# A selective state space block before a mixture of experts: statistics of x in the opening, x plus its norm by GpSimd, and seven of C's states multiplied by GpSimd

### What does this kernel compute?

```python
def _layernorm(x, axis=-1, eps=1e-05):
    m = jnp.mean(x, axis=axis, keepdims=True)
    v = jnp.var(x, axis=axis, keepdims=True)
    return (x - m) / jnp.sqrt(v + eps)
...
def _L0_attn_ref(x, norm_w, W_in, conv_w, conv_b, W_dt, b_dt, W_B, W_C, A_log, D_param, W_out, residual_scale):
    ...
    var = jnp.mean(x * x, axis=-1, keepdims=True)
    xn = x * jax.lax.rsqrt(var + 1e-06) * norm_w
    proj = xn @ W_in.T
    ...
    def step(h, inp):
        dA_t, dB_t, x_t, C_t, t = inp
        h = h * dA_t + dB_t * x_t[:, :, None]
        nrm = jnp.sqrt(jnp.sum(h * h, axis=(1, 2), keepdims=True))
        fac = jnp.minimum(20.0 / (nrm + 1e-08), 1.0)
        h = jnp.where(t % 10 == 0, h * fac, h)
        y = jnp.einsum('bdn,bn->bd', h, C_t) + D_param * x_t
        return (h, y)
    ...
    return x + scale * x_out
...
x = L0_attn_x
x = x + _L0_attn_ref(_layernorm(x, axis=-1), ...)
x = x + _L0_ffn_ref(_layernorm(x, axis=-1), ...)
```

### Which lines change?

- The loads of x for windows 2 to 8 are issued in the opening as well, into tiles that are still unused there, and VectorE makes the statistics of these windows in the opening and in the first segment, where it made one set per window before. The factors of the norm are made by GpSimd in groups of one, two, three and two windows, each a wider operation. The load of x into xt for each window stays, as the normed x is made from it.
- x plus its norm, for windows 2 to 8, is made by GpSimd in two operations over 512 elements per partition, in the third segment of a window; ScalarE made it in four operations of 128.
- GpSimd multiplies seven states of C (it was six), and VectorE nine (it was ten).
- GpSimd clears yg in the opening, in place of VectorE.

```diff
@@ -58,11 +58,14 @@
     NG = len(GRAN)
     SQROW = 208
 
-    CP0 = 10
+    CP0 = 9
     CGRP = [(0, 6), (6, CP0)]
     NP = NST - CP0
 
     PARTS = 3
+
+    XGRP = [(2, 3), (3, 5), (5, 9)]
+    LGRP = [(1, 2), (2, 4), (4, 7), (7, 9)]
...
         xnT = sb("xnT", [P, B, GRID])
-        bst = sb("bst", [P, TILES, 6])
-        mv = sb("mv", [P, TILES, 2])
-        lnp = sb("lnp", [P, 10, TILES])
+        bst = sb("bst", [P, NWIN, TILES, 6])
+        mv = sb("mv", [P, NWIN, TILES, 2])
+        lnp = sb("lnp", [P, NWIN, 8, TILES])
...
+
+        xe = [z[:, (26 + v) * TILES * P:(27 + v) * TILES * P].rearrange("p (i m) -> p i m", i=TILES) for v in range(4)]
+        xe += [h2b[:], h2T[:], u[:, 1].rearrange("p h c -> p (h c)")[:, 0:TILES * DM].rearrange("p (i m) -> p i m", i=TILES)]
...
@@ -655,6 +666,15 @@
 
             for q in range(2):
                 sp.dma_start(xxr[q * GRID:(q + 1) * GRID, :, :], xq[q, WIN - 3:WIN - 3 + GRID]).then_inc(ld_x1, 16)
+
+            for v in range(2, NWIN):
+                t0 = WIN * v - 3
+                n = min(GRID, T - t0)
+                for q in range(2):
+                    sp.dma_start(xe[v - 2][q * GRID:q * GRID + n, :, :], xq[q, t0:t0 + n]).then_inc(ld_xe[group_of(XGRP, v)], 16)
+                    if n < GRID:
+                        sp.dma_start(xe[v - 2][q * GRID + n:(q + 1) * GRID, :, :],
+                                     xq[q, 0:GRID - n]).then_inc(ld_xe[group_of(XGRP, v)], 16)
...
 
-            a1, nmean = lnp[:, 4, :], lnp[:, 5, :]
-
-            def ln_pool(v, part):
-                if part == 0:
-                    pool.wait_ge(ln_stat, v + 1)
-                    at_least(pool, xx_made, v)
-                    at_least(pool, xn_ready, v)
+            def ln_pool(g, part):
+
+                a, b = LGRP[g]
+                each = lambda t: t.unsqueeze(1).to_broadcast([P, b - a, TILES])
+                twice = lambda t: t.unsqueeze(2).to_broadcast([P, b - a, 2, TILES])
                 n = [2 * part]
 
                 def step(ins):
                     n[0] += 1
                     ins.then_inc(ln_small, 1)
-                    pool.wait_ge(ln_small, LNK * (v - 1) + n[0])
+                    pool.wait_ge(ln_small, LNK * g + n[0])
 
                 if part == 0:
-                    step(pool.tensor_tensor(lnp[:, 6:8, :], mv[:, :, 1].unsqueeze(1).to_broadcast([P, 2, TILES]),
-                                            eps2[:], ALU.add))
-                    step(pool.tensor_tensor(lnp[:, 0, :], lnp[:, 6, :], neghalf_e[:], ALU.pow))
+                    pool.wait_ge(ln_stat, b)
+                    step(pool.tensor_tensor(lnp[:, a:b, 6:8, :], twice(mv[:, a:b, :, 1]),
+                                            eps2[:].unsqueeze(1).to_broadcast([P, b - a, 2, TILES]), ALU.add))
+                    step(pool.tensor_tensor(lnp[:, a:b, 0, :], lnp[:, a:b, 6, :], each(neghalf_e[:]), ALU.pow))
                 elif part == 1:
-                    step(pool.tensor_tensor(lnp[:, 1, :], lnp[:, 7, :], neghalf_e[:], ALU.pow))
-                    step(pool.tensor_tensor(nmean, mv[:, :, 0], minus4[:], ALU.mult))
+                    step(pool.tensor_tensor(lnp[:, a:b, 1, :], lnp[:, a:b, 7, :], each(neghalf_e[:]), ALU.pow))
+                    step(pool.tensor_tensor(lnp[:, a:b, 5, :], mv[:, a:b, :, 0], each(minus4[:]), ALU.mult))
                 else:
-                    step(pool.tensor_tensor(lnp[:, 2:4, :], nmean.unsqueeze(1).to_broadcast([P, 2, TILES]),
-                                            lnp[:, 0:2, :], ALU.mult))
-                    step(pool.tensor_tensor(a1, lnp[:, 0, :], ones4[:], ALU.add))
+                    step(pool.tensor_tensor(lnp[:, a:b, 2:4, :], twice(lnp[:, a:b, 5, :]), lnp[:, a:b, 0:2, :], ALU.mult))
+                    step(pool.tensor_tensor(lnp[:, a:b, 4, :], lnp[:, a:b, 0, :], each(ones4[:]), ALU.add))
...
+
+            def add_norm(v):
+
+                pool.wait_ge(ld_x, 32 * (v - 1))
+                pool.wait_ge(st_xx, 16 * v)
+                each = lambda t: t.unsqueeze(2).to_broadcast([P, TILES, DM])
+                pool.tensor_tensor(xx[:], xt[:], each(lnp[:, v, 4, :]), ALU.mult).then_inc(xx_half, 1)
+                pool.wait_ge(xx_half, v - 1)
+                pool.tensor_tensor(xx[:], xx[:], each(lnp[:, v, 2, :]), ALU.add).then_inc(xx_made, 1)
 
             def make_u(v, hf):
...
@@ -904,6 +931,9 @@
             pool.iota(iota_i[:], [[1, P]], base=0, channel_multiplier=0).then_inc(const_pool, 1)
             pool.iota(sidx[:], [[0, NT]], base=NT, channel_multiplier=NT).then_inc(const_pool, 1)
             for part in range(3):
+                ln_pool(0, part)
+            pool.memset(yg[:], 0.0).then_inc(yg_zero, 1)
+            for part in range(3):
                 ln_pool(1, part)
             split_c(0)
             pool.wait_ge(pre_done, 1 + H)
@@ -922,15 +952,13 @@
                     out_pool(o)
                 if s == 5 and v1 < NWIN:
                     make_u(v1, 1)
-                if v2 < NWIN:
-                    if s == 0 and w > 0:
-                        ln_pool(v2, 0)
-                    if s == 1:
-                        if w == 0:
-                            ln_pool(v2, 0)
-                    if s == 2:
-                        ln_pool(v2, 1)
-                        ln_pool(v2, 2)
+                if S in (1, 2):
+                    ln_pool(2, S)
+                if S == 4:
+                    ln_pool(3, 1)
+                    ln_pool(3, 2)
+                if s == 2 and v2 < NWIN:
+                    add_norm(v2)
                 if s == 3 and v1 < NWIN:
                     split_c(v1)
                 if s == 4 and v1 < NWIN:
@@ -940,6 +968,10 @@
                     if s == 3 and 0 <= o < NWIN - 2:
                         out_pool(o)
                     products(S + 1, [1])
+                    if S == 0:
+                        ln_pool(2, 0)
+                    if S == 2:
+                        ln_pool(3, 0)
                     root(S + 1)
             c_last(NSEG - 1)
             out_pool(NWIN - 1)
@@ -1002,20 +1034,13 @@
 
             def norm_x(v):
 
-                act.wait_ge(ln_small, LNK * v)
+                act.wait_ge(ln_small, LNK * (group_of(LGRP, v) + 1))
+                act.wait_ge(ld_x, 32 * (v - 1))
                 at_least(act, xT_done, v)
                 for i in range(TILES):
-                    ins = act.activation(xnb[:, i, :], xt[:, i, :], ACT.Identity, scale=lnp[:, 1, i:i + 1],
-                                         bias=lnp[:, 3, i:i + 1])
+                    ins = act.activation(xnb[:, i, :], xt[:, i, :], ACT.Identity, scale=lnp[:, v, 1, i:i + 1],
+                                         bias=lnp[:, v, 3, i:i + 1])
                 ins.then_inc(xn_ready, 1)
-
-            def add_norm(v):
-
-                at_least(act, st_xx, 16 * v)
-                for i in range(TILES):
-                    ins = act.activation(xx[:, i, :], xt[:, i, :], ACT.Identity, scale=lnp[:, 4, i:i + 1],
-                                         bias=lnp[:, 2, i:i + 1])
-                ins.then_inc(xx_made, 1)
...
                 if S == 0:
+                    act.wait_ge(ln_stat, 6)
                     steps_tanh(0, 0, 27, 32)
                 decay(NG * S + 3)
...
@@ -1222,8 +1248,6 @@
                         norm_x(v2)
                     if prep:
                         scale_dt(v1)
-                    if ln:
-                        add_norm(v2)
                 elif s == 3:
...
@@ -1274,8 +1298,13 @@
 
             def ln_in(v):
 
-                src, ready, count = ((xt, ld_x0, 64), (xxr, ld_x1, 32), (xt, ld_x, 32 * (v - 1)))[min(v, 2)]
-                ln_stats(v, src, bst, mv, ready, count, stat_step, ln_stat)
+                if v < 2:
+                    src, ready, count = ((xt, ld_x0, 64), (xxr, ld_x1, 32))[v]
+                else:
+                    g = group_of(XGRP, v)
+                    a, b = XGRP[g]
+                    src, ready, count = xe[v - 2], ld_xe[g], 32 * (b - a) + (32 if b == NWIN else 0)
+                ln_stats(v, src, bst[:, v], mv[:, v], ready, count, stat_step, ln_stat)
 
             def norm_x(v):
...
                 dve.wait_ge(y_done, S + 1)
                 dve.wait_ge(sg_made, 2 * (w + 1))
+                if S == 0:
+                    dve.wait_ge(yg_zero, 1)
                 if s == 0:
                     at_least(dve, op_done, w - 1)
...
@@ -1460,10 +1491,12 @@
             dve.wait_ge(const_pool, 2)
             for hf in range(H):
                 dve.tensor_scalar(diag_d[:, hf, :], ident[:], dpar[:, hf:hf + 1], None, ALU.mult).then_inc(rs_s, 1)
+            ln_in(2)
             dve.wait_ge(w_x1, 1)
             dve.wait_ge(w_rest, 1)
             make_xc(0, 0)
-            dve.memset(yg[:], 0.0).then_inc(const_dve, 1)
+            ln_in(3)
+            ln_in(4)
             make_xc(0, 1)
             norm_x(1)
             add_norm(1)
...
```

(44 more changed lines are left out.)

### Where does the old version spend its time?

One profiled execution on the slowest core, in us unless ns is written; L12 is line 12 of the kernel. 1 busy time (PEld: TensorE's weight loads), 2 busy tenths in 40 slices (PEclk: granted clock), 3 DMA queues, 4 the chain that ended last, 5 costly groups with the idle time before them and its releaser, 6 DMA issues.

```text
span 730.0 us, 12812 instructions
## 1 busy us (share of the span) xinstructions
PE 608.0 (83%) x3988; PEld 474.3 (65%) x3988; DVE 579.0 (79%) x918; ACT 581.5 (80%) x1218; POOL 591.3 (81%) x567
## 2 busy tenths in 40 slices
PE   5687989899979988997988999898888794189784
PEld 3345667767757776775766766676767774179774
DVE  5687899899899989989898999889898982843221
ACT  4899989999999999999899999999989731234330
POOL 4487889999999989999898999998798860177775
PEclk9799899999999999998999999999988887579998
DMA  5341423155145424614542272344125202137561
GB/s 159 119 156 39 149 81 116 58 145 160 61 145 145 127 63 126 178 61 143 147 124 66 82 209 70 106 118 150 59 77 178 64 15 66 57 121 210 172 174 60
DMA packets 61735, 83.17 MB, mean 114 GB/s; under 512 B 14998, under 2 KB 47544, under 8 KB 61672
## 3 DMA queue, kind: packets, MB, share of 16 engines
q1 hardware_dynamic: 57896, 76.07, 35.0%
q0 software_dynamic: 2560, 6.08, 2.9%
q10 hardware_dynamic: 1216, 0.27, 0.2%
HBM read 69.81 MB, written 12.80 MB: 113 GB/s over the span
## 4 chain that ended last, share of the span: by engine, by line
ACT 30%; PE 19%; issue 19%; POOL 16%; DVE 12%; DMA 2%; POOLq 0%; SPq 0%; DVEq 0%; ACTq 0%
ACT z L1098 12%; POOL h L855 8%; ACT ps L989 7%; DVE h L1367 7%; PE ps L1725 7%; POOL h L869 4%; PE ps L1617 2%; POOL out_dram L373 2%; PE ps L588 2%; ACT L1059 2%; PE ps L601 1%; ACT dtb L1059 1%; ACT xx L1016 1%; PE ps L1699 1%; ACT L1098 1%
## 5 line engine op out<-in xcount | busy, mean ns | idle before, releaser
L1367 DVE TENSOR_TENSOR_SCAN h<-ps,h 128x902 f32<-128x902 f32 x204 | 320.3, 1609 | 34.1 <-ACT ps L989 24.2
L855 POOL TENSOR_TENSOR h<-u,scr 128x640 f32<-128x640 f32 x208 | 298.1, 1461 | 2.4
L1725 PEld LDWEIGHTS ps<-h,ident 128*128 128x128 f32 x1632 | 238.2, 198 | 23.9 <-issue 20.7
L1725 PE MATMUL ps<-h,ident 128*128 128x160 f32 x1632 | 242.7, 309 | 3.3 <-issue 3.3
L1098 ACT ACTIVATE z<-dtb,asc 128x240 f32<-128x240 f32 x576 | 237.4, 484 | 0.3
L989 ACT ACTIVATE ps<-z 128x820 f32<-128x820 f32 (+1 forms) x208 | 138.2, 689 | 15.7 <-DVE h L1367 8.6
L869 POOL TENSOR_TENSOR h<-h,scr 128x960 f32<-128x960 f32 (+1 forms) x52 | 105.9, 2037 | 1.1 <-DVE h L1383 1.1
L1418 DVE TENSOR_TENSOR h<-h,ps 128x640 f32<-128x640 f32 (+2 forms) x169 | 106.3, 642 | 0.2
L1617 PE MATMUL ps<-xnT,wT 128*128 128x488 f32 x144 | 76.2, 644 | 0.5 <-ACT xnT L974 0.5
L1699 PE MATMUL ps<-sqb,sel 128*8 128x32 f32 x832 | 34.0, 196 | 37.1 <-ACT sqb L999 27.1
L1699 PEld LDWEIGHTS ps<-sqb,sel 128*8 128x8 f32 x832 | 27.6, 92 | 52.6 <-ACT sqb L999 45.0
(11 more groups left out here) (193 smaller groups left out, 821.0 us busy)
## 6 DMA issues: line engine op xcount, KB each, us to landing
scr<-b_d SPq DMA_DIRECT2D x52, 640.0 KB, 4.6
scr<-c_d SPq DMA_DIRECT2D x52, 240.0 KB, 4.7
z<-in_L_ffn_w_dram SPq DMA_DIRECT2D x32, 256.0 KB, 3.3
cdg<-cdg_d SPq DMA_DIRECT2D x52, 93.8 KB, 2.1
xx_d<-xx SPq DMA_DIRECT2D x8, 256.0 KB, 2.0
xxr<-xx_d SPq DMA_DIRECT2D x8, 256.0 KB, 2.8
rows_d<-h2b SPq DMA_DIRECT2D x16, 120.0 KB, 2.0
rows_d<-xxr SPq DMA_DIRECT2D x16, 120.0 KB, 2.2
```

What stands on the lines that cost most here:

```text
L855: pool.tensor_tensor(o.rearrange("p (n b) t -> p n b t", b=B), us.unsqueeze(1).to_broadcast([P, nn, B, SEG]), bb[:, S % RING, n0 * BS:(n0 ...
L1367: dve.tensor_tensor_scan(hs, region(G)[:, 0:(r1 - r0) * SLOT], hs, 0.0, ALU.mult, ALU.add).then_inc(gscan, 1)
L1725: pe.matmul(ps[:, YB, 0:H * BS], ident[:], hr[:, :, n * B:(n + 1) * B, 0:SEG], start=(n == 0), stop=False)
```

### How fast was the old version?

| what | value |
|---|---|
| time, median of 3 | 734.55 us (733.6 to 736.49) |
| time of the profiled execution | 731.72 us |
| its span | 730.0 us |
| busy share: TensorE, VectorE, ScalarE, GpSimd | 83%, 79%, 80%, 81% |
| chain that ended last, by engine | ScalarE 30%, TensorE 19%, issue 19%, GpSimd 16%, VectorE 12% |
| four products of a segment (GpSimd, L855), mean of one | 1461 ns x208 |
| scan (VectorE, L1367), mean of one | 1609 ns x204 |
| tanh of the step (ScalarE, L1098), mean of one | 484 ns x576 |

### What was predicted before the run?

VectorE, ScalarE and GpSimd, nearly equally loaded, were taken as locked together by one exchange per segment. Six windows 1.1 us shorter, window 0 and opening 0.5 us longer, last two unchanged: 7 us less, 727.5 us, between 721 and 736.

### Faster or slower?

New time over old: 1.0118, so slower.

| kernel | median us | ratio to before, 95% interval |
|---|---|---|
| before (10 runs) | 734.08 | |
| changed (8 runs) | 742.82 (739.75 to 746.36) | 1.0118 (1.0091 to 1.0145) |

The change costs 8.7 us. Its profiled execution is one of its longest (746.33 us) and that of the kernel before is shorter than its median, so a difference of the two profiles (spans of 744.6 and 730.0 us) overstates the loss: 14.6 us against 8.7 us of the medians.

The account below looks back on a forecast made before the run.

Parts of the forecast that it names:

- the extra loads fall into idle time: Opening and window 0: the added loads of x use idle time; 0.5 us more there in all.
- the wide factors bring back some 8 us of GpSimd's work: GpSimd: about 23 us of powers and small operations go; some 8 us return in window 0 and the opening, in wider forms.
- not 18: GpSimd, whole kernel: net 18 us more work, against some 30 us of waiting over the segment loop.
- a window gets 1.1 us shorter: Six windows of the segment loop: gains and losses by segment sum to 1.1 us less for each.
- the 7 that was written: Whole kernel: 7 us less, from six shorter windows, a longer window 0 and opening, and two unchanged windows.
- VectorE's 0.17 us per segment: VectorE's multiplication of C: one state fewer is worth 0.17 us, 51 times, 8.6 us.
- segments where VectorE, or the small work on GpSimd, was last give back 0.2 to 0.7 us: Within a window: segments ended by VectorE or GpSimd's scalar work get 0.2 to 0.7 us shorter.
- the fourth segment grows by 0.2 to 0.3 us: Fourth segment: GpSimd splits C and makes the second norm's factors without any wait, so it grows 0.2 to 0.3 us.
- the last two windows stay as they are: Last two windows: the change was forecast to gain nothing there.
- The way to the other side: Segment loop: GpSimd becomes last in most segments and the time ends near 743 us; chance of slower 0.13.
- GpSimd's 0.34 us in every segment: GpSimd's multiplication of C grows from 960 to 1120 elements: 0.34 us more, 51 times, 17.5 us.

### Why was the prediction wrong?

- **That the extra loads fall into idle time (0.5 us more for opening and window 0 together): wrong, and the main cause of the measured outcome.** The sixteen issues did not leave SyncE's queue free for what stood behind them. The store of window 0's x plus norm went out at 22.27 us and not at 12.30, VectorE stood 6.02 us for it, and the first restart of the state came 4.1 us late. With the sixteen loads alone put into the kernel before, it took 739.21 us instead of 734.34: 4.9 us, where the whole change lost 8.7. With the loads placed in gaps of the queue and one group of factors moved out of window 0, the whole change took 734.68 us beside 732.54 for the kernel before.
- **That the wide factors bring back some 8 us of GpSimd's work, at little cost in time: wrong in both, and the second cause.** The factors of windows 2 to 8 took seven times 2.8 us before and come back as 4.1, 5.9 and 4.1 us: 14.1 us, all in the opening and window 0. With the rest, GpSimd is busy 26.9 us more, and not 18. The last group stands ahead of GpSimd's part in the norm exchange in the fifth segment of window 0. The fifth and sixth segments took 24.5 us together, where they had taken 21.5. In the two kernels with this group moved to later windows they took 21.7 us, and with the loads alone 21.6. The sixth also ran at a lower granted clock (0.82, and 0.94 before), and how much of the 3.0 us is the clock's own is not separated. Window 0 as a whole grew by 4.1 us.
- **That a window gets 1.1 us shorter: wrong by all of it.** Six windows times 1.1 us were the whole forecast gain; at the full clock window 3 takes 64.54 us before and after. (The terms, 6.6 us less and 0.5 more, give 6.1 us less and not the 7 that was written; it decides nothing here.) Three parts make up the zero. The statistics and factors taken out of the windows, without the other two parts, left the window at 64.55 us. x plus its norm made by GpSimd, on top of that, brought it to 64.25. The seventh state, on top of both, brought it back to 64.54; alone in the kernel before, it made the window 0.3 us longer, as VectorE's 0.17 us per segment became a wait before the restart, and left the time at 734.63 us beside 733.99.
- **That segments where VectorE, or the small work on GpSimd, was last give back 0.2 to 0.7 us: the gain came, and the next segment took it back.** The fifth segment got 0.84 us shorter and the sixth 0.75 us longer. With the statistics and factors alone it was 0.82 and 0.82. The kernel before already held the answer, as its window 6 has no statistics in the fifth segment. Fifth and sixth segment of its windows 3 and 6 (start and end, length, VectorE's busy time, granted clock, share and rate of the DMAs):

```profile
281.57:292.38 10.81, 10.17 (x20) 1.00 0.31 78
292.38:302.68 10.30, 9.84 (x13) 1.00 0.69 194
477.33:487.32 9.99, 9.19 (x12) 1.00 0.27 69
487.32:498.43 11.11, 9.85 (x12) 1.00 0.63 196
```

  Windows 3 and 6 take 64.54 and 64.55 us. The trace of the changed kernel shows who was behind it, in one window (start, time, idle before, who ended it):

```profile
284.68 0.56 ACT L1021 ACTIVATE ps<-z 128x460 f32<-128x460 f32 x1 [1.03 <-DVE h L1398]
...
291.87 0.62 DVE L1370 SCALAR_TENSOR_TENSOR h<-ps,h 128x256 f32<-128x256 f32 x1 [0.87 <-PE ps L1739]
...
306.56 3.14 DVE L1398 TENSOR_TENSOR_SCAN h<-ps,h 128x902 f32<-128x902 f32 x2 [0.83 <-ACT ps L1021]
```

  In the sixth segment the third scan waits 0.83 us for ScalarE's exponentials: what VectorE gained in the fifth it waits for ScalarE in the sixth. ScalarE in turn idles 1.03 us in the fourth segment, as the program lets it run only as far ahead as the two banks that the scans free. So of its relief in a window (busy 62.25 us with x plus its norm, 60.82 without) only 0.3 us came through. That ScalarE is last in the sixth segment is read from these waits; no run made its work there shorter.
- **That the fourth segment grows by 0.2 to 0.3 us as GpSimd has no slack in it: right**, 12.01 to 12.28 us, and 12.27 with the seventh state alone. The restart there waits 0.87 us for the factor. With the state moved back the changed kernel has 11.80 us there, so the state costs more in it (0.48 us), and ScalarE's relief hides a part.
- **That the last two windows stay as they are: not settled.** In the profile they are 2.2 us longer together, at a lower clock.
- **The way to the other side, 743 us by GpSimd's 0.34 us in every segment and its two long operations: the number came true and the mechanism did not, which is luck.** With ten states multiplied by VectorE again, the changed kernel still lost 1.16%, against 1.18% with nine, and the two long operations came with a window 0.30 us shorter.

What stays open is the last 0.26% of the change with its loads in gaps. In its profile window 0 is 0.9 us longer, and window 1 is 0.6 us longer with the moved factors; the rest lies in windows 5 to 7, which have the same longer segments at a lower granted clock as in the changed kernel. But the ten executions of that kernel range from 733.59 to 739.17 us and only one near the upper end was profiled, so it isn't shown that the median run has them.

### What carries over to other kernels?

A load that lands in idle time isn't free: SyncE issued its transfers one after the other in the order of the program, and the price was what stood behind the loads. So list the queue's later entries with the times at which they are needed, and put new loads into its gaps. Where engines exchange something every step, as here, don't add up an engine's relief: take it segment by segment, and ask who is last in this segment and in the next. Look first for a stretch of the old trace in which the work that you want to remove is already absent. When an early repair moves a wait and not the time, look for the second transfer in the same queue.

### What did the runs show that had not been expected?

- The same two DMAs that clear C's table took 1.07 us to issue behind the first fifteen loads of the opening, and 3.30 us with sixteen loads of x more ahead of them (4.02 us in the run with the loads alone, whose table is a ninth larger). The store behind them took 1.11 us and not 0.34. No run shows which of the transfers in flight holds up the issue.
- GpSimd's power grows with the elements per partition: 1.01 us for 4, 1.65 us for 8, 2.28 and 2.69 us for 12. Three windows in one operation save a quarter or less, which is why 14.1 us came back and not 8.
- TensorE's granted clock differed between equal segments of one execution: the fifth segment took 10.00 us at 1.00 in window 4 and 12.57 us at 0.76 in window 5, though TensorE had idled alike in the two fourth segments before them (three gaps of 1.0, 0.7 and 1.0 us). No run shows what made the difference.
- In the opening, TensorE stood 9.3 us before the first norm sum (4.9 us before the change). Behind the stand the sixteen small matmuls of the norm took 1.02 us in both kernels, and 0.63 us where 1.00 was granted. The Trainium skill, TensorE: Matmul & The Clock Gate, Part 1, says that the lower clock is the default and that activity releases it; the trace agrees. The longer stand did not lower the clock of the first segment (0.89, and 0.86 before). The fourth to sixth segments of window 0 had 0.79, 0.90 and 0.82 (0.84, 0.90 and 0.94 before).
